# One-core Trainium2 kernel of two convolution layers: shorter preparation, a 67-column downsampling matmul, earlier first coefficients and sigmoid table, another bank for the second norm's bias

## Chip, cores and metric

One Trainium2 chip (trn2), one core. The metric is device microseconds of one execution, as the median of several runs.

## What is computed

The input is (16, 64, 128, 128) in float32; both layers keep that shape.

```
# layer 0
y = x + bias;  y = repeat 2x in both directions;  y = conv_same(y, up_filter 12x12)
y = where(y >= 0, y, 0.2 * y) * sqrt(2)
y = conv_same(y, dn_filter 12x12);  y = mean over 2x2
# layer 1, per image and channel statistics
y = ln2d(x, ln1_w, ln1_b)                  # (x - mean) / sqrt(var + eps) * w + b over H, W
y = dwconv3(pw(y, pw1_w, pw1_b), dw_w, dw_b)   # 64 -> 128 channels, then 3x3 per channel
y = y[:64] * y[64:]
w = sigmoid(pw(mean(y), sca_w, sca_b));  y = pw(y * w, pw2_w, pw2_b)
x = x + beta1 * y
y2 = pw(ln2d(x, ln2_w, ln2_b), pw3_w, pw3_b);  y2 = pw(y2[:64] * y2[64:], pw4_w, pw4_b)
return x + beta2 * y2
```

## The kernel before, in words

The order of work is written out by hand for each engine and tied together with semaphores; nothing is scheduled by a planner. Each engine executes its own program in order.

**Preparation.** DVE checks whether both filters are products of a column and a row (`rank_known`), then makes two band matrices for PE (`band`, L1166 to L1175): for each of two axes it builds 13 masks over 512 columns (256 for the upsampling, 2 x 128 for the downsampling) from `tap_of` (L1170) and sums them with a reduction (L1173). POOL makes index tiles, nine products of the first pointwise weight with the nine taps (`tapped`, L555), sums of taps for the border corrections (`sum_taps`, `corr_o`, L560 to L573), edge masks (L577 to L586), and 15 copies of the bias (`bias_bc`, L590). PE transposes the products (L767 to L774), ACT copies them out (L979, L981; `taps_staged`). `bands_ready` and `taps_staged` release PE into the first layer.

**First layer.** 1024 images in 256 units of 4, as a software pipeline of phases `g` (`each_phase`): in phase g, x matmuls for units g and g-1 (`up_rows`, L668, into banks 0 and 7), z matmuls for unit g-2 (`up_cols`, L675), down rows for unit g-3 and down columns for unit g-4 (`down`, L683). The band is nonzero only in part of its columns: `up_*` streams UP_N = 134 of 256, `down` DOWN_N = 68 of 128, at the columns DOWN_AT = (0, 60). `down` splits its 128 output rows into two 64-wide column halves. A float32 matmul shows as two records. POOL adds the bias (L601), ACT copies x out of the bank (L990), scales z (L999) and copies the down rows (L1008), DVE takes the leaky maximum (L1229) and copies y (L1240), SP stores y in `l0_out`. From phase 32 on DVE also takes statistics of the stored output (`bn1`, L1294), by batches, up to batch 13. Four phases (256 to 259) empty the pipeline. After phase 256 DVE aggregates the statistics of batches 0 to 13 (`gather_first`, L1307), and PE exchanges the halves' sums (`swap_first`, L781) after phase 258.

**Between the layers.** DVE computes the norm coefficients of 14 batches (`coefs_first`, L1328 to L1340), with a square root on ACT (L1088), and picks those of batch 0 (`use_first`, L1344). ACT normalizes the first two chunks (`norm_chunk`, L1047), DVE casts chunk 0 to its high part (`split_half`, L1413), POOL forms the low part in four pieces (`split_lo`, L634), and PE may start the first convolution (L852).

**Second layer.** 16 batches in 32 slots of 4 x 128 pixels each in two halves; batch b's convolution (`conv_block`, L852 and L869) runs beside batch b-1's tail: the attention (PE L921, ACT sigmoid L1106, DVE `wbd2_b` L1487), the second pointwise (L888) in slots 1 to 8, the second norm (DVE L1374, PE L876, ACT L1060, DVE L1387 to L1397) in slots 9 to 11, then in slot 11 on DVE the scaled weights (`w3_rows_b` L1505, `w3_part` L1508 and L1510) and in slot 12 their bias (PE L932, DVE `bias3` L1514), and the third and fourth pointwise (`ffn_block`, L906 and L897) from slot 13 on, with `x2_hi` on ACT (L1067) and `x2_lo` on POOL (L643). The small matmuls of attention and second norm write to `spare`, bank 5, into which L906 writes too; so PE waits for `bias3` before L906 (`w3_ready`). Pass b has the convolution of batch b and the tail of batch b-1; pass 16 has a tail alone.

## Time and profile before

| | |
|---|---|
| median of 3 runs | 4174.08 us (4172.43 to 4174.68) |
| the profiled execution, its own time | 4172.07 us |
| its span in the profile | 4170.2 us |
| PE busy | 4007.3 us (96%) |
| DVE busy | 2624.5 us (63%) |
| ACT busy | 2442.8 us (59%) |
| POOL busy | 1407.3 us (34%) |
| first layer's first matmul | at 49.78 us |
| first convolution of the second layer | at 1613.55 us |

Times of rows are us from the span's start. PE is the matmul row of the tensor engine; its records are pipelined, so their durations overlap and busy time is no sign of peak rate. What counts is where PE sits idle, and what ended that wait.

### The profile page before, as it was taken

What the parts mean: (1) busy time and instruction counts of PE and PEld (TensorE: products, weight loads), DVE (VectorE), ACT (ScalarE), POOL (GpSimd) and SP (SyncE); (2) the same over time, 40 slices, a digit from 0 to 9 for tenths busy, and PEclk for the clock granted to TensorE, in tenths of its full rate; (3) what the DMA queues carried; (4) which work ended last, traced back from release to release, by engine and by line L of the source; (5) the groups of instructions that cost most, each with busy time, mean ns of one, the idle gap of its engine ahead of it and who ended that gap; (6) DMA issues with size and microseconds to landing.
All of it is one profiled execution on the core that took longest, in us unless ns stands there. A gap on an engine that the chain in (4) does not pass through costs nothing.

```text
span 4170.2 us, 129992 instructions
## 1 busy us (share of the span) xinstructions
PE 4007.3 (96%) x49344; PEld 3124.1 (75%) x49344; DVE 2624.5 (63%) x4568; ACT 2442.8 (59%) x3783; POOL 1407.3 (34%) x1125
## 2 busy tenths in 40 slices
PE   5999999999999998999999999999999999999995
PEld 5999999999999996666666666666666666666662
DVE  7566666666666665666666666666666666666666
ACT  3767777776777763364564564564564564564564
POOL 3111111111111113354454454454454454454441
PEclk8999999999999998999999999999999999999999
DMA  1354444444444445744544544544544544544532
GB/s 51 88 132 133 131 131 133 129 133 130 132 132 130 133 129 119 159 107 94 142 106 94 141 106 94 141 106 94 141 106 94 140 106 95 140 106 96 139 84 71
DMA packets 366305, 486.35 MB, mean 117 GB/s; under 512 B 30048, under 2 KB 292448, under 8 KB 341600
## 3 DMA queue, kind: packets, MB, share of 16 engines
q1 hardware_dynamic: 362928, 484.73, 47.1%
q8 instruction: 39, 0.64, 0.1%
q14 instruction: 90, 0.74, 0.1%
q10 hardware_dynamic: 3248, 0.24, 0.1%
HBM read 350.65 MB, written 134.22 MB: 116 GB/s over the span
## 4 chain that ended last, share of the span: by engine, by line
PE 81%; DVE 9%; issue 6%; ACT 4%; DMA 0%; DVEq 0%; POOL 0%; ACTq 0%; SPq 0%; POOLq 0%
PE bank L869 19%; PE bank L683 19%; PE bank L675 12%; PE bank L852 11%; PE bank L668 6%; PE bank L888 5%; PE bank L906 4%; PE bank L897 3%; DVE gate L1453 2%; DVE split L1413 2%; ACT t_gate L1055 1%; ACT t_gate L1078 1%; PE bank L858 1%; DVE t_out L1465 1%; DVE gate L1424 1%
## 5 line engine op out<-in xcount | busy, mean ns | idle before, releaser
L869 PE MATMUL bank<-split,w_hi 128*128 128x512 f32 x4608 | 1210.5, 408 | 0.0
L634 POOL TENSOR_TENSOR split<-rawc,split 64x640 fp32r<-64x640 f32 (+1 forms) x512 | 785.4, 1534 | 822.9 <-DVE split L1413 784.4
L869 PEld LDWEIGHTS bank<-split,w_hi 128*128 128x128 f32 x4608 | 834.9, 190 | 189.9 <-issue 19.6
L1229 DVE TENSOR_TENSOR gate<-gate,bank 128x512 f32<-128x512 f32 x1024 | 635.2, 682 | 529.0 <-ACT gate L999 528.8
L1055 ACT ACTIVATE t_gate<-bank,col_o 64x512 f32<-64x512 f32 x512 | 350.2, 684 | 926.7 <-PE bank L869 922.2
L1424 DVE SCALAR_TENSOR_TENSOR gate<-bank,col_o,t_gate 64x512 f32<-64x512 f32 x512 | 380.6, 743 | 798.5 <-ACT t_gate L1055 740.3
L683 PE MATMUL bank<-t_out,gate 128*64 128x68 f32 x24576 | 800.4, 225 | 2.8 <-DVE gate L1229 1.3
L683 PEld LDWEIGHTS bank<-t_out,gate 128*64 128x64 f32 x24576 | 763.7, 137 | 35.8 <-DVE gate L1229 2.4
L675 PE MATMUL bank<-t_out,res 64*128 64x134 f32 x8192 | 772.7, 278 | 0.0
L675 PEld LDWEIGHTS bank<-t_out,res 64*128 64x128 f32 x8192 | 722.2, 187 | 18.4 <-issue 0.2
L601 POOL TENSOR_TENSOR res<-res,rawc 128x512 f32<-128x512 f32 x256 | 266.2, 1040 | 1262.7 <-PE bank L668 1254.3
L852 PE MATMUL bank<-split,w_lo 64*128 64x512 f32 x4608 | 602.2, 401 | 17.8 <-POOL split L634 17.8
L668 PE MATMUL bank<-t_out,res 64*128 64x134 f32 x4096 | 578.0, 282 | 19.9 <-DVEq L1175 19.9
L852 PEld LDWEIGHTS bank<-split,w_lo 64*128 64x128 f32 x4608 | 444.9, 185 | 173.3 <-issue 64.1
L643 POOL TENSOR_TENSOR part<-res,part 128x512 fp32r<-128x512 f32 x256 | 328.6, 1284 | 654.4 <-ACT part L1067 649.9
L1008 ACT ACTIVATE gate<-bank 128x512 f32<-128x512 f32 x512 | 306.0, 598 | 408.3 <-PE bank L683 408.3
L999 ACT ACTIVATE gate<-bank 128x512 f32<-128x512 f32 x1024 | 531.4, 625 | 1.5 <-PE bank L675 1.3
L668 PEld LDWEIGHTS bank<-t_out,res 64*128 64x128 f32 x4096 | 505.9, 188 | 20.3 <-DVEq L1175 20.1
L1078 ACT ACTIVATE t_gate<-bank,bias 64x512 f32<-64x512 f32 x512 | 349.3, 682 | 219.1 <-PE bank L906 212.6
L1453 DVE SCALAR_TENSOR_TENSOR gate<-bank,bias,t_gate 64x512 f32<-64x512 f32 x512 | 382.8, 748 | 61.0 <-ACT t_gate L1078 55.4
L906 PEld LDWEIGHTS bank<-part,w_part 64*128 64x128 f32 x1536 | 127.7, 185 | 255.7 <-issue 194.4
L990 ACT ACTIVATE res<-bank 128x512 f32<-128x512 f32 x512 | 278.1, 595 | 68.3 <-PE bank L668 67.8
(141 smaller groups left out, 3198.4 us busy)
## 6 DMA issues: line engine op xcount, KB each, us to landing
rawc<-l_out SPq DMA_DIRECT2D x192, 576.0 KB, 7.5
res<-in_x SPq DMA_DIRECT2D x256, 256.0 KB, 3.0
l_out<-res SPq DMA_DIRECT2D x256, 256.0 KB, 2.3
stage<-l_out SPq DMA_DIRECT2D x512, 128.0 KB, 2.9
res<-l_out SPq DMA_DIRECT2D x128, 512.0 KB, 7.0
out_y<-t_out SPq DMA_DIRECT2D x256, 256.0 KB, 3.1
rawc<-l_out SPq DMA_DIRECT2D x64, 544.0 KB, 7.1
stage<-in_L_conv_pw_w ACTq DMA_DIRECT2D x4, 32.0 KB, 3.2
```

The source lines that it names most:

```text
L634: pool.tensor_tensor(low, rawc[lanes, slot, half * HALF_ROWS + lo:half * HALF_ROWS + hi, :], low, ALU.subtract).then_inc(split_done, 1)
L668: return nc.tensor.matmul(X_BANKS[i][:, m * UP + at:m * UP + at + UP_N], biased[rows, slot, 2 * i + m, :], band[rows, 0, at:at + UP_N], st ...
L675: return nc.tensor.matmul(Z_BANKS[2 * i + c][:, m * UP + at:m * UP + at + UP_N], s1[rows, par, 2 * i + m, c * P:(c + 1) * P], band[rows, 1 ...
L683: mm = nc.tensor.matmul(acc[cols:cols + TILE, at:at + DOWN_N], data[:, cols:cols + TILE], band[:, a, UP + k * P + at:UP + k * P + at + DOW ...
L852: nc.tensor.matmul(CONV_BANKS[(i + half) % 4][:, :], w_lo[lanes, t, :], window(lanes, half, t), start=(t == 0), stop=False, skip_group_che ...
L869: mm = nc.tensor.matmul(acc[:, :], w_hi[:, t, :], window(slice(0, P), i % 2, t), start=False, stop=(t == 8), skip_group_check=True)
L999: nc.scalar.activation(z[:, k, i, c, :, :].rearrange("p m u -> p (m u)"), Z_BANKS[2 * i + c][:, :], ACT.Copy, scale=SLOPE).then_inc(z_scal ...
L1055: nc.scalar.activation(t_gate[:, i % 2, :], CONV_BANKS[i % 4][C:P, :], ACT.Identity, bias=col_o[C:P, 2:3]).then_inc(tgate_ready, 1)
L1078: nc.scalar.activation(t_gate2[to, j % 2, :], bank[5 + half][of, :], ACT.Identity, bias=bias3[of, 1:2]).then_inc(tgate2_ready, 1)
L1229: nc.vector.tensor_tensor(zc, zc, Z_BANKS[2 * i + c][:, :], ALU.max).then_inc(z_ready, 1)
L1424: nc.vector.scalar_tensor_tensor(out=gate[lanes, at * N:(at + 1) * N], in0=CONV_BANKS[i % 4][0:C, :], scalar=col_o[0:C, 2:3], in1=t_gate[: ...
L1453: ins = nc.vector.scalar_tensor_tensor(out=gate2[lanes, j % 2, :], in0=bank[5 + half][lanes, :], scalar=bias3[lanes, 0:1], in1=t_gate2[lan ...
```

## The change

1. Two new index tiles, `reach_tap`, hold only the columns that are streamed: UP_N + 2 x DOWN_N = 268. POOL writes them ahead of its other index tiles. DVE masks those 268 columns and sums the 13 masks with five additions, each band with its own increment of `bands_ready`; PE waits for the second band only ahead of its first z matmul.
2. DOWN_N goes from 68 to 67 and DOWN_AT to (0, 61).
3. POOL: the 15 bias copies stand ahead of the nine products, the tap sums are made three at a time, and the edge masks move behind the first layer's loop.
4. `gather_first`, `coefs_first` and `use_first` work on batch 0 alone, in phase 256; ACT takes the square root in phase 256, and normalizes chunk 0 in phase 257 and chunk 1 in phase 258; DVE casts chunk 0 in phase 258. Batches 1 to 13 are aggregated behind the layer, their coefficients follow in slot 4 of batch 0.
5. Behind the second norm's square root ACT runs a sigmoid on one column into `attn_warm`.
6. The second norm's small matmuls write bank 3 (`norm_bank`); PE waits for `w3_part` only (`4 * b - 1`), and the wait for `bias3` stands in ACT's `ffn_block`.

```diff
-    DOWN_N = W // 2 + 4
+    DOWN_N = W // 2 + 3
...
+        REACH = UP_N + 2 * DOWN_N
+        reach_tap = sb("reach_tap", [P, REACH], I32)
...
+        norm_bank = bank[3]
...
+            for k in range(2):
+                lo = UP_N + k * DOWN_N
+                pool.iota(reach_tap[:, lo:lo + DOWN_N], [[-2, DOWN_N]], base=PAD_LO + P * k - 2 * DOWN_AT[k],
+                          channel_multiplier=1).then_inc(reach_index, 1)
+            for half in range(2):
+
+                pool.wait_ge(reach_index, 2 + half)
+                pool.iota(reach_tap[TILE * half:TILE * half + TILE, 0:UP_N], [[-1, UP_N]],
+                          base=PAD_LO + 1 - UP_AT[half] + P * half, channel_multiplier=2).then_inc(reach_index, 1)
+            pool.wait_ge(reach_index, 4)
...
+            pool.wait_ge(filt_landed, 48)
+            for b in range(1, B):
+                pool.tensor_copy(bias_bc[:, b, :], bias_bc[:, 0, :]).then_inc(bias_spread, 1)
+            if B > 1:
+                pool.wait_ge(bias_spread, B - 1)
...
+            taps = dwc[:, :].rearrange("p (r q) -> p r q", q=3)
+            lines = colsum[:, 0:6].rearrange("p (k n) -> p k n", n=3)
+            for k, of in enumerate((lambda n: taps[:, :, n], lambda n: taps[:, n, :])):
+                prep(nc.gpsimd.tensor_tensor(lines[:, k, :], of(0), of(1), ALU.add))
+                prep(nc.gpsimd.tensor_tensor(lines[:, k, :], lines[:, k, :], of(2), ALU.add))
+            for k in range(2):
+                prep(nc.gpsimd.tensor_scalar(corr_o[:, 2 * k:2 * k + 2], lines[:, k, 0:3:2], col_o[:, 1:2], -1.0,
+                                             ALU.mult, ALU.mult))
+                prep(nc.gpsimd.tensor_scalar(corr_o[:, 4 + 2 * k:6 + 2 * k], taps[:, 2 * k, 0:3:2], col_o[:, 1:2],
+                                             None, ALU.mult))
             for at in (32, 64):
...
-                                          band[:, a, UP + k * P + at:UP + k * P + at + DOWN_N],
+                                          band[:, a, UP_N + k * DOWN_N:UP_N + (k + 1) * DOWN_N],
...
+                    if isinstance(u, int) and u == 0 and i == 0 and c == 0:
+                        pe.wait_ge(bands_ready, 2)
...
             def phase_and_swap(g, k, live):
                 phase(g, k, live)
-                if isinstance(g, int) and g == UNITS + 2:
-                    swap_first(0, 0, EARLY)
+                if isinstance(g, int) and g == UNITS:
+
+                    pe.wait_ge(s1_out, UNITS * 2)
+                    swap_first(0, 0, 1)
...
-                nc.tensor.matmul(spare[:, 0:2], swap[:, :], mv[:, :], start=True,
+                nc.tensor.matmul(norm_bank[:, 0:2], swap[:, :], mv[:, :], start=True,
...
+                    if isinstance(b, int) and b == 0 and i == COEFS_AT:
+                        swap_first(1, 1, EARLY)
...
-                            pe.wait_ge(w3_ready, 4 * b)
+                            pe.wait_ge(w3_ready, 4 * b - 1)
...
+            def phase_and_first(g, k, live):
+                phase(g, k, live)
+                if isinstance(g, int) and g == UNITS:
+                    sqrt_first(0, 0, 1)
+                if isinstance(g, int) and g == UNITS + 1:
+                    act.wait_ge(ln1_ready, 1)
+                    norm_chunk(0, 0)
+                if isinstance(g, int) and g == UNITS + 2:
+                    norm_chunk(0, 1)
...
+                nc.scalar.activation(attn_warm[:, :], col[:, SCAB:SCAB + 1], ACT.Sigmoid)
...
+                if j == 0:
+
+                    act.wait_ge(w3_ready, b * 4 + 4)
...
+                    if isinstance(b, int) and b == 0 and i == COEFS_AT:
+                        sqrt_first(1, 1, EARLY)
...
-            dve.wait_ge(tap_index, 12)
+            dve.wait_ge(reach_index, 4)
             for a in range(2):
-                for lo, hi, f in ((0, UP, 0), (UP, BAND, 1)):
+                for lo, hi, f in ((0, UP_N, 0), (UP_N, REACH, 1)):
                     for t in range(PAIRS):
-                        ins = nc.vector.tensor_scalar(masked[:, t, lo:hi], tap_of[:, lo:hi], float(t),
+                        ins = nc.vector.tensor_scalar(masked[:, t, lo:hi], reach_tap[:, lo:hi], float(t),
                                                       pairs[:, 2 * f + a, t:t + 1], ALU.is_equal, ALU.mult)
                     prep(ins)
-                prep(nc.vector.tensor_reduce(band[:, a, :], masked[:, :, :].rearrange("p t o -> p o t"),
-                                             AX.X, ALU.add))
-            dve.sem_inc(bands_ready, 1)
-
+
+                for n in (6, 3):
+                    prep(nc.vector.tensor_tensor(masked[:, 0:n, :], masked[:, 0:n, :], masked[:, n:2 * n, :], ALU.add))
+                nc.vector.tensor_tensor(masked[:, 0, :], masked[:, 0, :], masked[:, 1, :], ALU.add)
+                prep(nc.vector.tensor_tensor(masked[:, 2, :], masked[:, 2, :], masked[:, 12, :], ALU.add))
+                prep(nc.vector.tensor_tensor(band[:, a, :], masked[:, 0, :], masked[:, 2, :], ALU.add))
+                dve.sem_inc(bands_ready, 1)
 
             dve.wait_ge(pe_prep, 10)
             for s in range(2):
...
+            def first_coefs():
+                coefs_first(0, 0, 1)
+                use_first(0)
+
+            def first_split():
+                dve.wait_ge(pads_zeroed, 1)
+                for half in range(2):
+                    split_half(0, 0, half)
+
...
                 def phase_and_stats(g, k, live):
+                    if isinstance(g, int) and g == UNITS:
+                        gather_first(stats1, 0, 1)
                     phase(g, k, live)
                     if isinstance(g, int) and g < OUT_PARTS:
                         weights_out(g)
                     if isinstance(g, int) and g == UNITS:
-                        gather_first(stats1, 0, EARLY)
+                        first_coefs()
+                    if isinstance(g, int) and g == UNITS + 2:
+                        first_split()
                 each_phase(dve, phase_and_stats, bn1)
...
+            gather_first(stats1, 1, EARLY)
+            dve.wait_ge(mv1_ready, 2)
...
+                    if isinstance(b, int) and b == 0 and i == COEFS_AT:
+                        coefs_first(1, 1, EARLY)
```

The order of three places, before and now. First DVE at the program's head: the end of the filter check, then the bands (`masked` lies in the tile named gate, `band` in t_out).

```order
L1157 SCALAR_TENSOR_TENSOR stage<-stage 128x288
L1161 TENSOR_REDUCE fits<-stage 128x1
L1163 CAST is_rank<-fits 128x1
L1170 TENSOR_SCALAR gate<-tap_of,pairs 128x256 x26
L1173 TENSOR_REDUCE t_out<-gate 128x512
L1170 TENSOR_SCALAR gate<-tap_of,pairs 128x256 x26
L1173 TENSOR_REDUCE t_out<-gate 128x512
L1181 TENSOR_SCALAR wsca<-bank 128x64 x2
```

now:

```order
L1204 TENSOR_REDUCE fits<-stage 128x1
L1206 CAST is_rank<-fits 128x1
L1213 TENSOR_SCALAR gate<-reach_tap,pairs 128x134 x26
L1218 TENSOR_TENSOR gate<-gate 128x1608
L1218 TENSOR_TENSOR gate<-gate 128x804
L1219 TENSOR_TENSOR gate<-gate 128x268
L1220 TENSOR_TENSOR gate<-gate 128x268
L1221 TENSOR_TENSOR t_out<-gate 128x268
L1213 TENSOR_SCALAR gate<-reach_tap,pairs 128x134 x26
L1218 TENSOR_TENSOR gate<-gate 128x1608
L1218 TENSOR_TENSOR gate<-gate 128x804
L1219 TENSOR_TENSOR gate<-gate 128x268
```

The masks are 134 wide instead of 256, and each reduction became five additions.

PE at the end of the first layer, phases 256 to 259 (L668 and L675 are now L686 and L693, L683 is L701, the swap L781 is L801):

```order
L668 MATMUL bank<-t_out,res 128x134
L675 MATMUL bank<-t_out,res 128x134 x12
L683 MATMUL bank<-t_out,gate 64x68 x48
L675 MATMUL bank<-t_out,res 128x134 x16
L683 MATMUL bank<-t_out,gate 64x68 x96
L781 MATMUL bank<-mv,swap 128x28
L683 MATMUL bank<-t_out,gate 64x68 x16
```

now:

```order
L686 MATMUL bank<-t_out,res 128x134
L693 MATMUL bank<-t_out,res 128x134 x12
L701 MATMUL bank<-t_out,gate 64x67 x48
L801 MATMUL bank<-mv,swap 128x2
L693 MATMUL bank<-t_out,res 128x134 x16
L701 MATMUL bank<-t_out,gate 64x67 x112
```

The swap matmul moved from behind phase 258 to behind phase 256, and has one batch's two columns instead of 28.

ACT in the loop over batches, the slot with the attention's sigmoid and the one with the second norm's square root (L1106 and L1060, now L1147 and L1105):

```order
L1055 ACTIVATE t_gate<-bank,col_o 64x512
L1106 ACT_TABLE_LOAD
L1106 ACTIVATE attn<-bank,col 128x1
L1052 REGISTER_ALU
L1055 ACTIVATE t_gate<-bank,col_o 64x512
```

```order
L1055 ACTIVATE t_gate<-bank,col_o 64x512
L1060 ACT_TABLE_LOAD
L1060 ACTIVATE lnt<-lnt 128x1
L1045 REGISTER_ALU
L1047 ACTIVATE rawc<-rawc,ln1ab 128x2304
```

now:

```order
L1100 ACTIVATE t_gate<-bank,col_o 64x512
L1147 ACTIVATE attn<-bank,col 128x1
L1097 REGISTER_ALU
L1100 ACTIVATE t_gate<-bank,col_o 64x512
L1097 REGISTER_ALU
L1100 ACTIVATE t_gate<-bank,col_o 64x512
```

```order
L1100 ACTIVATE t_gate<-bank,col_o 64x512
L1105 ACT_TABLE_LOAD
L1105 ACTIVATE lnt<-lnt 128x1
L1107 ACT_TABLE_LOAD
L1107 ACTIVATE attn_warm<-col 128x1
L1011 REGISTER_ALU
L1013 ACTIVATE rawc<-rawc,ln1ab 128x2304
```

The sigmoid has no table load ahead of it any more; a load and a sigmoid on one column follow the square root, ahead of the normalization.

## Rows read from the trace of the kernel before

**Rows 1.** The page: the chain that ended last by engine, and one group of matmuls.

```profile
PE 81%; DVE 9%; issue 6%; ACT 4%; DMA 0%; DVEq 0%; POOL 0%; ACTq 0%; SPq 0%; POOLq 0%
...
L683 PE MATMUL bank<-t_out,gate 128*64 128x68 f32 x24576 | 800.4, 225 | 2.8 <-DVE gate L1229 1.3
```

**Rows 2.** Who waited for whom: us in total, times, longest us.

```profile
PE bank L888 <- DVE wbd_b L1487: 17.3, 16, 1.3
...
PE bank L906 <- DVE bias L1514: 13.8, 16, 1.0
```

**Rows 3.** Timeline, first 52 us: start, us, engine, line, op [idle before, releaser].

```profile
9.57 7.28 POOL L555 TENSOR_SCALAR gate<-stage,dwc 128x128 f32<-128x128 f32 x9 [3.39 <-DMA stage<-in_L_conv_sca_w]
...
12.14 7.47 DVE L1170 TENSOR_SCALAR gate<-tap_of,pairs 128x256 f32<-128x256 int32 x26
...
16.95 4.06 PE L767 MATMUL bank<-stage,gate 128*128 128x128 f32 x18 [16.95 <-POOLq L557]
...
19.64 11.39 DVE L1173 TENSOR_REDUCE t_out<-gate 128x512 f32<-128x6656 f32 x1
...
26.89 0.19 POOL L573 TENSOR_TENSOR col_o<-col_o 128x1 f32<-128x1 f32 x1
...
28.34 1.54 PE L774 MATMUL bank<-stage 64*128 64x64 f32 x6
...
33.30 3.79 POOL L590 COPY rawc<-rawc 128x64 f32<-128x64 f32 x15
...
49.78 5.64 PE L668 MATMUL bank<-t_out,res 64*128 64x134 f32 x26 [19.89 <-DVEq L1175]
...
51.46 0.23 DVE L1191 CAST w_hi<-t_gate 128x128 fp32r<-128x128 f32 x1 [1.16 <-issue]
```

**Rows 4.** Timeline, 10.3 to 11.3 us: DVE and POOL side by side.

```profile
10.31 0.46 DVE L1153 SCALAR_TENSOR_TENSOR stage<-stage 128x288 f32<-128x288 f32 x1
10.32 0.92 POOL L555 TENSOR_SCALAR gate<-stage,dwc 128x128 f32<-128x128 f32 x1
```

**Rows 5.** Timeline of PE, within one phase of the first layer.

```profile
1002.41 0.27 PE L675 MATMUL bank<-t_out,res 64*128 64x134 f32 x1
...
1003.21 0.27 PE L675 MATMUL bank<-t_out,res 64*128 64x134 f32 x1
1003.41 3.11 PE L683 MATMUL bank<-t_out,gate 128*64 128x68 f32 x96
```

**Rows 6.** Timeline, 1580 to 1645 us: the seam between the layers.

```profile
1581.20 6.39 DVE L1307 BATCH_NORM_AGGREGATE mv<-gate 128x2 f32<-128x96 f32 x14
...
1584.31 3.12 PE L683 MATMUL bank<-t_out,gate 128*64 128x68 f32 x96
...
1602.60 4.40 ACT L1047 ACTIVATE rawc<-rawc,ln1ab 128x2176 f32<-128x2176 f32 x2 [1.26 <-DVE ln1ab L1344]
...
1606.27 13.19 POOL L634 TENSOR_TENSOR split<-rawc,split 64x512 fp32r<-64x512 f32 x8 [40.16 <-DVE split L1413]
...
1613.55 4.21 PE L852 MATMUL bank<-split,w_lo 64*128 64x512 f32 x18 [17.83 <-POOL split L634]
```

**Rows 7.** Timelines at 2204 to 2207 us: the attention in pass 4.

```profile
2204.56 1.28 ACT L1106 ACT_TABLE_LOAD   x1
...
2204.84 1.93 POOL L634 TENSOR_TENSOR split<-rawc,split 64x640 fp32r<-64x640 f32 x1 [10.91 <-DVE split L1413]
...
2206.15 0.71 DVE L1487 TENSOR_SCALAR wbd_b<-wbd,attn 128x128 f32<-128x128 f32 x1 [0.65 <-ACT attn L1106]
```

**Rows 8.** Timelines of DVE: the same line in pass 15 and in pass 16.

```profile
3924.96 1.02 DVE L1487 TENSOR_SCALAR wbd_b<-wbd,attn 128x128 f32<-128x128 f32 x1 [3.37 <-ACT attn L1106]
...
4077.19 0.29 DVE L1487 TENSOR_SCALAR wbd_b<-wbd,attn 128x128 f32<-128x128 f32 x1 [1.36 <-ACT attn L1106]
```

**Rows 9.** Timeline, 2261 to 2264 us: from `w3_part` to the third pointwise.

```profile
2261.11 0.29 DVE L1510 TENSOR_TENSOR w_part<-w_rows_b,w_part 128x128 fp32r<-128x128 f32 x1
...
2263.66 0.50 PE L906 MATMUL bank<-part,w_part 64*128 64x512 f32 x2 [0.86 <-DVE bias L1514]
```

More of the change, by code:

```diff
@@ L620, in _, with where @@
             by_rank(pool, separable, general)
+            def where(dst, n):
+                return nc.gpsimd.tensor_scalar(dst, part_of[:, 0:1] if dst.shape[-1] == 1 else part_of[:, :],
+                                               float(n), None, ALU.is_equal)
+            prep(where(edge_top[:, :], 0))
+            prep(where(edge_bottom[:, :], 1))
+            for dst, corners in ((edge_top, (4, 5)), (edge_bottom, (6, 7))):
+                for at, n in zip((0, W - 1), corners):
+                    prep(where(colsum[:, 7:8], n))
+                    prep(nc.gpsimd.tensor_tensor(dst[:, at:at + 1], dst[:, at:at + 1], colsum[:, 7:8], ALU.add))
+            for r in range(BLOCK_ROWS):
+                for s in range(2):
+                    prep(where(edge_cols[:, r, s:s + 1], 2 + s))
             pool.memset(split[:, :, :, 0:W + 2:W + 1].bitcast(F32), 0.0).then_inc(pads_zeroed, 1)
@@ L668, in up_rows @@
                 return nc.tensor.matmul(X_BANKS[i][:, m * UP + at:m * UP + at + UP_N], biased[rows, slot, 2 * i + m, :],
-                                        band[rows, 0, at:at + UP_N], start=(m == 0 and half == 0),
+                                        band[rows, 0, 0:UP_N], start=(m == 0 and half == 0),
                                         stop=(half == 1), skip_group_check=True)
@@ L780, in swap_first @@
                 pe.wait_ge(mv1_ready, n + 1)
-                nc.tensor.matmul((bank[7], spare)[n][:, 16:16 + 2 * (hi - lo)], swap[:, :],
+                nc.tensor.matmul((bank[7], spare, spare)[n][:, 16:16 + 2 * (hi - lo)], swap[:, :],
                                  mv1[:, lo:hi, :].rearrange("p b s -> p (b s)"), start=True,
@@ L1468, in add_ffn @@
                                                op0=ALU.mult, op1=ALU.add).then_inc(sum_ready, 1)
-            coefs_first(0, 0, EARLY)
-            use_first(0)
-            dve.wait_ge(pads_zeroed, 1)
-            for half in range(2):
-                split_half(0, 0, half)
+            gather_first(stats1, 1, EARLY)
+            dve.wait_ge(mv1_ready, 2)
             def batch(b, conv, tail, nxt):
```

126 lines of the change are left out of this document (55 added, 71 removed).

## The prediction

> **What bounds the kernel now.** I read the page first: the chain that ended last and the costliest group of matmuls [rows 1]. The chain lies on PE for 81%, and the 24576 records of the narrow downsampling matmul (L683) stood idle 2.8 us in all, so in the first layer PE is never kept waiting and a shorter matmul shortens the kernel. Then the waits, for the few us in which PE does wait in the second layer: 17.3 us for `wbd2_b` and 13.8 us for `bias3`, 16 times each [rows 2]. Then the timeline where nothing yet or nothing more covers a wait: the first 52 us, in which PE starts the first layer only at 49.78 [rows 3], and the seam between the layers, where PE waits 17.83 us for POOL [rows 6]. Of 4170.2 us those places hold what this change can get.
>
> **Preparation.** Before, DVE starts the bands at 12.14 and PE follows at 49.78: two rounds of 26 masks (7.47 us) and one reduction (11.39 us) [rows 3]. A mask of 256 columns costs 7.47/26 = 0.287 us; one of 134 about half, 0.16 us, so 4.2 us a round. The reduction becomes five additions over 1608, 804 and three times 268 elements; at the mask's 1.1 ns an element that is 3.6 us, with hand-overs 4.2 us. A round falls from 18.9 to 8.4 us. The first bands are there at 20.5 us, the second at 29, so they stop being last; POOL is late next. It gets four iotas more (about 0.9 us) and the 15 bias copies (3.79 us, until 37.1 before) ahead of its nine products, which start at about 11.1 instead of 9.57 and by themselves end at 18.4. The sums behind them, 17.0 to 27.1 us before, are 13 instructions instead of about 38, 0.265 us each: 3.5 us. PE's matmuls L767 take 4.06 us behind the products, L770 to L774 another 2.8 us behind sums and products (27.08 to 29.88), the branch 1.16 us as on DVE at 51.46 [rows 3]. With no collision: 18.4 + 4.1 + 2.8 + 1.2 = 26.5 us.
>
> There is a collision. The reduction left POOL alone: its small sums ran beside it. An addition with both inputs in SBUF does not: POOL's product at 10.32 took 0.92 us against 7.28/9 = 0.81 with its gap, and DVE had such an instruction in flight from 10.31 [rows 4]. The new additions of the first round (1.7, 0.85 and 0.3 us) meet POOL's last two products and its first sums; I charge 2.1 us to POOL, for PE at 28.6, and between 26.5 and 29.8. The second round ends then near 31, still ahead of PE's first z matmul, some 5 us after its start. Gain 49.8 - 28.6 = **21.2 us** (20 to 23.3).
> The Trainium skill says, in "SBUF — State Buffer", section "Who interferes with whom", that a VectorE instruction with two SBUF inputs excludes a GpSimd instruction that reads SBUF for its whole length, and that `tensor_reduce` never contends. This speaks against swapping the reduction for additions, and the rows agree as far as they go. By that rule the gain is the 21.2; without it 23.3.
>
> **67 columns.** Two L683 matmuls for the two column halves run side by side. A pair of L675 (134 columns) starts every (1003.21 - 1002.41)/7 = 0.114 us; 48 pairs of L683 with 68 columns take 3.11 us, less the last record's 0.22 us: 0.061 us a pair with the stalls [rows 5]. So 66 columns are worth about 0.054 us, one column 0.8 ns a pair. 12288 pairs: **10.2 us** (0 to 11). Nothing hides behind these, by the 2.8 us of idle time [rows 1]. What might take the place is the weight load: L767 (18 records, 128 columns streamed, 128 loaded) and L774 (6 records, 64 streamed, 128 loaded) both keep 0.22 us a record [rows 3], so a load costs as much per column as a stream and the longer one counts. The down matmuls load 64 columns and stream 68, then 67; three columns remain.
>
> **The seam.** Now the batch-0 coefficients wait for all 14 aggregations (6.39 us, from 1581.20), the end of the layer and a branch; ACT normalizes at 1602.60, POOL starts 3.67 us later and PE 7.28 us after that, at 1613.55 [rows 6]. In the new order one aggregation stands ahead, the swap matmul comes a phase and a half earlier, behind the block before the one at 1584.31, and the coefficients are ready near 1585, while PE runs that one. ACT is delayed some 0.5 us by the square root (its table load stands ahead of the wait, in a gap) and PE by as much. ACT gets to the first chunk after the last copy of that block, near 1588.7, if PE's block ends at 1588. The same 3.67 us, of which DVE's copy of y takes some, and 7.28 us, and 0.6 us for that copy: 1600.3. Gain **13.3 us** (9 to 15.5). Price on the way: the 2.2 us normalization stands ahead of ACT's copy of the last down_rows, so PE's last two blocks shift by about 1.5 us; they end near 1594, before POOL is done, and cost nothing. The 13 other aggregations (5.9 us) follow on DVE until about 1603.5, and chunk 1's casts until 1606.3; DVE's first gate is due at 1607, PE needs chunk 1 at 1616, POOL has it by 1611. The second swap matmul in batch 0 costs PE **0.4 us**.
>
> **Sigmoid table.** In the loop the load takes 1.28 us, and from its start to DVE's `wbd2_b` it is 1.59 us with the sigmoid; DVE sat idle for 0.65 us of it [rows 7]. That looks like 0.65 us a pass, but `wbd2_b` took 0.71 us and ended 0.09 us after POOL's piece of 2204.84 to 2206.77; with POOL quiet it takes 0.29 us [rows 7, 8]. In 12 of the 16 passes with a tail (3 to 14) the row looks like this, with DVE's idle time and the duration adding up to 1.35 us each time. Started 0.65 us sooner it still meets the same piece and ends with it. So these 12 give **0**. In passes 2 and 15 DVE has been idle 3.37 us and the duration of 1.02 us says that POOL's piece began only shortly before [rows 8]; the earlier start slips in ahead of it: 1.1 us each. Pass 1 keeps its load (the table in place is the square root's), and pass 16 gives 0.6 us. In all **2.8 us** (0 to 10.6, the latter if all 12 gave 0.65).
>
> **Bias bank.** PE's `w3_part` matmul waits 0.86 us for `bias3`, itself behind two casts and a gate; `w3_part` was done at 2261.11 + 0.29 = 2261.40, 2.26 us before PE began at 2263.66 [rows 9]. With `bias3` in bank 3 and its wait on ACT, PE needs only `w3_part`. But the early table load stands ahead of ACT's normalization and the gate after it: about 1.45 us later, and with it `w3_part`, at 2262.85. PE is free at 2262.8. Gain 0.75 us in 15 passes, 0.4 us in the last: **11.6 us** (-3 to 13.8). Behind it: ACT's `t_gate2` starts 0.6 us later, DVE catches up in its 1 to 3 us of idle time, and POOL's pieces end about 0.1 us before PE wants them.
> A row on the table load alone: ACT's sigmoid starts at once behind it. The Trainium skill ("ScalarE: Activation LUTs", "What ACT_TABLE_LOAD costs") adds a drain of about 1.38 us to every switch, 2.66 us in all. The row with 1.28 and 1.59 us disagrees; by the rule the added load would throw the bias gain away, which is rival 3.
>
> **Sum.** 21.2 + 10.2 + 13.3 - 0.4 + 2.8 + 11.6 = 58.7 us. The profiled execution took 4172.07 us (span 4170.2): 4113.4. The median of the runs is 2.0 us above it: **4115.4 us**, 1.4% less.
>
> **Rivals.**
> 1. *The narrower matmul gives nothing* (the load or a fixed cost per pair binds, or 67 is streamed like 68). For it: 0.061 us holds 4 ns beyond the 0.057 of 68 columns. Against it: L774 and L767. 4125.6. Chance 0.10.
> 2. *The sigmoid gain is real*: DVE takes its turn in the middle of POOL's piece or the pieces shift. 12 x 0.65 = 7.8 us more: 4107.6. Against it: the sum of 1.35 us in every such pass. 0.10.
> 3. *The early table load costs ACT more than its 1.28 us*: another 1.4 us on ACT puts `w3_part` 0.6 us later than the old start. The bias term turns from 11.6 to about -9, the sum to 38.1: 4136. Against it: the sigmoid's start in [rows 7]. 0.05.
> 4. *The seam gives half*: ACT's two normalizations between the last copies starve PE until after 1597, or the casts collide with POOL's pieces; 6 us less: 4121.4. 0.10.
> 5. *Slower.* Streams now begin at odd columns (134 + 67 = 201) and write PSUM from column 61. If such a stream ran below one column per step, each of 12288 pairs would cost more. Place: PE, all of the first layer. The other terms give 48.5 us, so from 3.9 ns a pair more than now the kernel stands still; if the 6144 odd pairs cost half as much again (+28 ns), it is 172 us less 48.5: 4298. Nothing in the trace has an odd start, L675's 134 columns from 122 and 0 are even; nor is there a sign of packing. 0.03.
>
> **The numbers.** The forecast with its own bounds has 0.62: 4107 to 4121. The range takes in rivals 1, 2 and 4 and leaves out 3 and 5: 4102 to 4128. Runs here agree within about 0.2%, 8 us, which is what can be told from no change; all cases but the fifth lie further below. Faster 0.95, within it 0.02, slower 0.03.
>
> **What would show it.** PE's first L693 at 27 to 29.5 us and POOL's last sum near 24.6. The phase, L693 block to L693 block, 40 ns shorter. PE's first convolution 11 us or so after the last matmul of the block at 1584, instead of 26. `wbd2_b` in passes 3 to 14 starting earlier, yet ending with POOL's piece, and PE's 1.1 us of idle time there unchanged. No wait of PE for `bias3`, and a short one for `w3_part` or none. I am wrong on a term if its wait is gone and the next one is as long; on the whole if the phase gets longer.

## The result: 44.8 us faster, 14 us less than forecast

| | before | after |
|---|---|---|
| median, us | 4174.38 (4 runs, 4172.43 to 4175.98) | 4129.56 (4 runs, 4127.52 to 4133.00) |
| ratio, 95% interval | | 0.9894 (0.9878 to 0.9909) |
| profiled execution, span | 4172.07, 4170.2 | 4130.76, 4128.0 |

The forecast was 4115.4 us, its range 4102 to 4128: the result lies outside, 1.6 us above. In the traces the change gave 42.2 us of span where 58.7 were forecast.

The page after. First the chain, then the group of the down matmuls (records | busy us, mean ns of one | idle before):

```profile
PE 81%; DVE 8%; issue 6%; ACT 4%; DVEq 0%; ACTq 0%; POOL 0%; DMA 0%; SPq 0%; POOLq 0%
...
L701 PE MATMUL bank<-t_out,gate 128*64 128x67 f32 x24576 | 798.5, 223 | 2.2 <-ACT gate L1045 2.2
```

L701 is the down matmul, L683 in [rows 1]. It is narrower by a column, but 24576 of them are busy 798.5 us as against 800.4, and PE waits 2.2 us ahead of them in all. A mean of overlapping records says little about their pace; the phase says it (below).

The waits of PE that answer to [rows 2], us in total, times, longest:

```profile
PE bank L910 <- DVE wbd_b L1546: 14.0, 14, 1.2
...
PE bank L928 <- DVE w_part L1571: 2.4, 13, 0.2
```

The wait for `bias3` is gone (13.8 us before); in its place is one for `w_part`, 2.4 us. The one for `wbd2_b` keeps its 1.1 to 1.2 us in passes 3 to 14 and is gone in two, as forecast.

**Where the time went, stretch by stretch**, from the starts of PE's matmuls in the two traces (us; a pass runs from one attention matmul to the next):

```
                                            before    after   gained  forecast
span start to first layer's first matmul     49.78    29.93    19.9     21.2
first layer: 67 columns                                         0.5     10.2
end of the first layer and seam                                14.4     13.3
first convolution to pass 1                 116.67   117.01    -0.3     -0.4
15 passes                                  2345.79  2335.19    10.6     13.4
last pass                                    87.22    90.59    -3.4      1.0
```

The second and third lines share the stretch from the first layer's first matmul to the first convolution (1563.76 before, 1548.87 after). Up to phase 253 of 256 the two traces run at one pace but for 0.5 us; that much is put down to the columns and the rest to the seam. The stretch took 1548.25 to 1550.14 us in the traces with 67 columns, so 0.5 us is not told apart from nothing.

**Preparation.** Timeline after, start and duration:

```profile
11.43 7.18 POOL L576 TENSOR_SCALAR gate<-stage,dwc 128x128 f32<-128x128 f32 x9
...
12.55 5.59 DVE L1213 TENSOR_SCALAR gate<-reach_tap,pairs 128x134 f32<-128x134 int32 x26
18.17 2.92 DVE L1218 TENSOR_TENSOR gate<-gate 128x1608 f32<-128x1608 f32 x2
...
18.79 1.31 POOL L583 TENSOR_TENSOR colsum<-dwc 128x3 f32<-128x3 f32 x1 [0.18 <-POOL gate L576]
20.19 0.96 POOL L584 TENSOR_TENSOR colsum<-colsum,dwc 128x3 f32<-128x3 f32 x1
21.22 0.39 POOL L583 TENSOR_TENSOR colsum<-dwc 128x3 f32<-128x3 f32 x1
...
25.71 0.69 POOL L595 TENSOR_SCALAR col_o<-colsum,col_o 128x1 f32<-128x1 f32 x1
26.50 0.80 PE L790 MATMUL bank<-stage 128*128 128x128 f32 x2 [3.58 <-POOLq L597]
...
29.93 5.61 PE L686 MATMUL bank<-t_out,res 64*128 64x134 f32 x26 [0.73 <-issue]
```

PE's start has the cause that was forecast, POOL's sums; at 29.93 us it lies just above the 29.8 that the prediction allowed. (The sign "PE's first L693 at 27 to 29.5" names the wrong line: L693 is the z matmul, which starts 5 us later; the first matmul of the layer is L686.) The collision is plain: two sums of 3 elements take 1.31 and 0.96 us beside DVE's additions (L1218), the next 0.39. POOL ends at 26.4 instead of 24.6. The masks take 0.215 us each, not 0.16. In the ten profiled runs of kernels with this preparation (three with other numbers of columns) PE started at 29.35 to 30.98, so 19.9 is near the upper end of what it gives.

**The seam.** Timeline after:

```profile
1561.13 0.38 PE L801 MATMUL bank<-mv,swap 128*128 128x2 f32 x2
...
1564.26 3.12 PE L701 MATMUL bank<-t_out,gate 128*64 128x67 f32 x96
...
1567.91 2.19 ACT L1013 ACTIVATE rawc<-rawc,ln1ab 128x2176 f32<-128x2176 f32 x1
...
1572.44 6.21 POOL L652 TENSOR_TENSOR split<-rawc,split 64x512 fp32r<-64x512 f32 x4 [20.79 <-DVE split L1407]
...
1578.80 1.65 PE L874 MATMUL bank<-split,w_lo 64*128 64x512 f32 x6 [5.52 <-POOL split L652]
```

The block at 1564.26 is the one at 1584.31 in [rows 6]; the first convolution comes 11.42 us after that block's end where 11 were forecast, and 26 before. PE's wait for POOL fell from 17.83 to 5.52 us.

**A pass.** ACT in pass 4, then the start of the third pointwise, after:

```profile
2218.27 0.20 ACT L1105 ACTIVATE lnt<-lnt 128x1 f32<-128x1 f32 x1 [0.41 <-DVE lnt L1470]
2218.49 1.28 ACT L1107 ACT_TABLE_LOAD   x1
2219.78 0.20 ACT L1107 ACTIVATE attn_warm<-col 128x1 f32<-128x1 f32 x1
2219.89 2.30 ACT L1013 ACTIVATE rawc<-rawc,ln1ab 128x2304 f32<-128x2304 f32 x1
...
2225.30 0.29 DVE L1571 TENSOR_TENSOR w_part<-w_rows_b,w_part 128x128 fp32r<-128x128 f32 x1
...
2225.64 0.97 PE L928 MATMUL bank<-part,w_part 64*128 64x512 f32 x6 [0.18 <-DVE w_part L1571]
...
2232.94 2.97 POOL L652 TENSOR_TENSOR split<-rawc,split 64x640 fp32r<-64x640 f32 x2 [0.16 <-POOL part L661]
...
2236.04 2.16 PE L874 MATMUL bank<-split,w_lo 64*128 64x512 f32 x16
```

The early table load and its sigmoid hold ACT for 1.48 us, and normalization, gate, `w_part` and POOL's splits come that much later. PE now takes off behind `w_part` with 0.18 us of idle time (0.86 before, behind `bias3`). The first low-part convolution of the next chunk, some 10 us later, starts right behind POOL, 0.13 us after 2235.91; counted from L928 it starts 0.11 us later than before, and ends 0.21 us later.

### The profile page after: what moved, and what is told of

Same layout as the page of the kernel before. It is cut to its first block, busy times and chain, and to the rows that moved or that the text cites. A ratio compares the mean times of both kernels' runs of the same rounds, so it can differ in the third digit from the quotient of the medians.

```text
span 4128.0 us, 130030 instructions
## 1 busy us (share of the span) xinstructions
PE 4015.4 (97%) x49346; PEld 3121.3 (76%) x49346; DVE 2615.0 (63%) x4586; ACT 2447.0 (59%) x3801; POOL 1407.3 (34%) x1104
## 4 chain that ended last, share of the span: by engine, by line
PE 81%; DVE 8%; issue 6%; ACT 4%; DVEq 0%; ACTq 0%; POOL 0%; DMA 0%; SPq 0%; POOLq 0%
PE bank L891 19%; PE bank L701 19%; PE bank L693 13%; PE bank L874 11%; PE bank L686 6%; PE bank L910 5%; PE bank L928 5%; PE bank L919 3%; DVE gate L1515 2%; DVE split L1407 1%; ACT rawc L1013 1%; ACT t_gate L1100 1%; ACT t_gate L1128 1%; PE bank L880 1%; DVE t_out L1527 1%
## 5 line engine op out<-in xcount | busy, mean ns | idle before, releaser
L701 PE MATMUL bank<-t_out,gate 128*64 128x67 f32 x24576 | 798.5, 223 | 2.2 <-ACT gate L1045 2.2
L701 PEld LDWEIGHTS bank<-t_out,gate 128*64 128x64 f32 x24576 | 762.3, 136 | 35.4 <-issue 1.5
L693 PE MATMUL bank<-t_out,res 64*128 64x134 f32 x8192 | 772.2, 278 | 0.4 <-DVE gate L1275 0.4
L693 PEld LDWEIGHTS bank<-t_out,res 64*128 64x128 f32 x8192 | 721.6, 187 | 18.4 <-issue 0.5
L686 PE MATMUL bank<-t_out,res 64*128 64x134 f32 x4096 | 578.0, 282 | 0.7 <-issue 0.7
L661 POOL TENSOR_TENSOR part<-res,part 128x512 fp32r<-128x512 f32 x256 | 328.6, 1283 | 649.1 <-ACT part L1114 644.6
L686 PEld LDWEIGHTS bank<-t_out,res 64*128 64x128 f32 x4096 | 505.8, 188 | 1.1 <-issue 1.1
L928 PEld LDWEIGHTS bank<-part,w_part 64*128 64x128 f32 x1536 | 128.7, 187 | 245.7 <-issue 198.2
```

The lines of the kernel that those rows point to most:

```text
L686: return nc.tensor.matmul(X_BANKS[i][:, m * UP + at:m * UP + at + UP_N], biased[rows, slot, 2 * i + m, :], band[rows, 0, 0:UP_N], start=(m ...
L693: return nc.tensor.matmul(Z_BANKS[2 * i + c][:, m * UP + at:m * UP + at + UP_N], s1[rows, par, 2 * i + m, c * P:(c + 1) * P], band[rows, 1 ...
L701: mm = nc.tensor.matmul(acc[cols:cols + TILE, at:at + DOWN_N], data[:, cols:cols + TILE], band[:, a, UP_N + k * DOWN_N:UP_N + (k + 1) * DO ...
```

## The experiments

For a pass I give three numbers, means over passes 3 to 14: *gap*, from the start of the convolution matmul ahead of the first FFN matmul (the third pointwise, L928) to that one; *rest*, from there to the next attention matmul; and *attention*, from the attention matmul to the second pointwise, in pass 2. Before: 1.27, 93.64, 6.18. After: 0.58, 93.87, 4.74. With every run, the kernel before ran on the same chip; its medians were 4172.94, 4173.22 and 4171.54 us in the three groups below.

### First group: the early table, the bank, the columns

**table_back** takes the early sigmoid out.

```diff
                 nc.scalar.activation(lnt[:, 4:5], lnt[:, 3:4], ACT.Sqrt).then_inc(std_ready, 1)
-                nc.scalar.activation(attn_warm[:, :], col[:, SCAB:SCAB + 1], ACT.Sigmoid)
```

> The changed kernel without its early sigmoid, so that ScalarE loads that table where it did before. Theory A (the early load is a cost in most passes: with the sigmoid it holds ScalarE for 1.48 us ahead of the normalization of a chunk, so ScalarE's gates, VectorE's w_part and POOL's split come 1.5 us later): PE's idle time ahead of the first FFN matmul falls from 0.58 to about 0.24 us and the rest of a pass from 93.87 to 93.65 us, 0.56 us in each of 15 passes = 8.4 us; lost are 1.4 us in passes 2 and 15 and 0.6 us in pass 16. Together 4129.6 - 8.4 + 3.4 = 4124.6 us. Theory B (the term of the prediction: nothing in passes 3 to 14, 2.8 us in the rest): 4132.4 us, with 0.58 us unchanged. Separate from both: if TensorE's low clock in the first 6 us of the tail goes away too, 2 to 3 us less under either.

4126.04 us (4125.74 to 4127.90), ratio 0.9888 (0.9873 to 0.9903). Gap 0.32, rest 93.62, attention 6.19; 15 passes take 2331.4 us instead of 2335.1. Theory A held: each pass gets back 0.26 + 0.25 us, passes 2 and 15 lose 1.4 and 1.3. The table that was to bring 2.8 us cost about 3.7 in the passes. The intervals of the two ratios overlap; the split by stretch does not rest on them.

**table_late** puts that sigmoid elsewhere.

```diff
-                nc.scalar.activation(attn_warm[:, :], col[:, SCAB:SCAB + 1], ACT.Sigmoid)
...
                     nc.scalar.activation(t_out[:, o // 2 % 2, o % 2, :], t_out[:, o // 2 % 2, o % 2, :],
                                          ACT.Identity, bias=col[:, OUTB:OUTB + 1]).then_inc(outb_ready, 1)
+                if j == 6:
+                    nc.scalar.activation(attn_warm[:, :], col[:, SCAB:SCAB + 1], ACT.Sigmoid)
```

> The early sigmoid moved to the seventh FFN block of a pass, after the output bias of that block. Theory A: the 0.56 us in each of 15 passes comes back (8.4 us), and passes 2, 15 and 16 keep their 3.4 us: 4121.2 us, the idle time ahead of the first FFN matmul near 0.24 us. Theory B (where the load stands does not matter): 4129.6 us. A third way: 1.48 us of ScalarE inside the FFN blocks holds up a gate that PE waits for, up to 1.5 us in each of 15 passes: up to 4143 us.

4113.45 us (4111.89 to 4114.88), ratio 0.9857 (0.9842 to 0.9872): 16 us below the changed kernel, and 8 below what theory A gave. Gap 0.32, attention 4.75 as expected, but rest 93.11, 0.51 us less than with the table merely put back. The timelines at the same place of pass 8, table_back first:

```profile
2882.65 1.27 POOL L661 TENSOR_TENSOR part<-res,part 128x512 fp32r<-128x512 f32 x1 [1.98 <-ACT part L1112]
2883.05 2.29 DVE L1405 CAST split<-rawc 128x1280 fp32r<-128x1280 f32 x2
...
2888.48 0.74 PE L928 MATMUL bank<-part,w_part 64*128 64x512 f32 x4 [0.54 <-DVE gate L1513]
```

and table_late:

```profile
2877.10 1.28 ACT L1134 ACT_TABLE_LOAD   x1
2878.08 1.56 DVE L1407 CAST split<-rawc 128x1280 fp32r<-128x1280 f32 x2
...
2879.19 1.59 POOL L661 TENSOR_TENSOR part<-res,part 128x512 fp32r<-128x512 f32 x1 [3.49 <-ACT part L1112]
```

Without the late load POOL's subtraction (L661) starts 0.40 us ahead of DVE's two casts and they take 2.29 us; everything behind them on DVE is 0.73 us late, and PE waits 0.54 us for a gate. With it ACT hands POOL its work 1.5 us later. The two still overlap, but now POOL comes in when the casts have run for 1.11 us: the casts take 1.56 us, and it is POOL's subtraction that grows, from 1.27 to 1.59. The Trainium skill ("SBUF — State Buffer", "Who interferes with whom") says that a cast may take the port pair that VectorE shares with GpSimd, and that whoever issues first keeps it for the whole instruction. The trace agrees: 2.29 us of casts behind POOL against 1.56 ahead of it.

**bank_back** undoes the bank of the coefficients alone; PE waits for `bias3` again, and ACT's wait for it goes.

```diff
-        norm_bank = bank[3]
+        norm_bank = spare
...
-                            pe.wait_ge(w3_ready, 4 * b - 1)
+                            pe.wait_ge(w3_ready, 4 * b)
```

> The changed kernel with the coefficients and the bias sum back in the bank of the FFN's first half, and PE's wait for the bias restored. Theory A: in the changed kernel VectorE makes the bias 2.2 us after w_part, and w_part is already 1.5 us late because of the early table load, so PE's idle time ahead of the first FFN matmul is not the 1.25 us of the kernel before but 0.58 + 2.2 = 2.8 us; POOL's 0.22 us is absorbed: 2.0 us in each of 15 passes, 4129.6 + 30 = 4160 us. Theory B (the two edits don't touch each other): the idle time is 1.25 us as in the kernel before, 0.69 us in each of 15 passes, 4140.0 us.

4168.43 us (4165.76 to 4169.74), ratio 0.9988 (0.9979 to 0.9997). Gap 2.78 as theory A had it; rest 93.6 in some passes and 95.1 in others, which is the rest of the 39 us, and which neither theory had. In this kernel PE waits so:

```profile
PE bank L928 <- DVE bias L1572: 35.5, 15, 2.4
```

The 95.1 has a cause in the trace. In six passes (2, 3, 5, 8, 10 and 12) the granted clock falls to 0.50 (1.2 GHz) about when PE takes up work behind the wait of 2.4 us, and these are the six with a rest of 95.1 to 95.2. The 4 us around and behind that point in pass 2, then in pass 4, where it does not fall (the columns are explained under tail_busy; the clock is the third number from the end):

```profile
1918.00:1922.00 4.00, 3.45 (x18) 2.72 (x20) 2.20 (x7) 1.72 (x3) 3.76 (x3) 0.57 0.00 0
...
2237.00:2241.00 4.00, 3.83 (x28) 2.91 (x29) 2.29 (x7) 2.00 (x3) 3.61 (x4) 1.00 0.00 0
```

With the 0.9 us of idle time of the kernel before, no pass lost its clock there.

**cols64**: `DOWN_N = W // 2`, which leaves out the taps of three output columns.

> The changed kernel with 64 columns for each down matmul instead of 67: it leaves out the taps of three output columns that reach over the middle. Theory F (a matmul of this shape has a floor of 30.5 ns that its columns don't set): pairs stay at 61.0 ns, 4129.6 us. Theory C (the columns count, and an odd number or an odd first column ate the gain of 67): 3 columns fewer and even again, 0.417 ns a column x 24576 matmuls = 31 us less, 4099 us, and more if odd costs something by itself.

4122.88 us (2 runs), ratio 0.9881 (0.9862 to 0.9899). The first layer is 6.3 us shorter, where theory C wanted 31. A block of 96 matmuls:

```profile
1003.58 3.08 PE L701 MATMUL bank<-t_out,gate 128*64 128x64 f32 x96
```

### Second group: why table_late gains, the tail, more columns

**delay_only** is table_back with two activations of no use at that place.

```diff
+                if j == 6:
+                    for k in range(2):
+                        nc.scalar.activation(idle[:, k, :].rearrange("p (a n) -> p a n", a=4), w_hi[:, 0:4, :].bitcast(F32),
+                                             ACT.Identity, bias=col[:, OUTB:OUTB + 1])
```

> The kernel of table_back (no early sigmoid) with two idle activations of 128x512, some 1.2 us of ScalarE, at the place where table_late has its table load. In table_late a pass lost 0.54 us more than with the table merely put back: VectorE's two casts after that place took 1.56 us instead of 2.29. Theory D (the delay alone does it: POOL's subtraction for the FFN starts later and no longer lies over the second cast): the casts take 1.56 us here too, the rest of a pass after the first FFN matmul is 93.1 us instead of 93.6, 0.5 us in each of 15 passes, and passes 2 and 15 stay as in table_back: 4126.0 - 7.7 = 4118.3 us. Theory T (it needs the table itself out of the way): 4126 us, casts 2.29 us. A third way: 1.2 us is too short a delay, the casts overlap in part, 4119 to 4126 us.

4117.91 us (4117.05 to 4118.65), ratio 0.9867 (0.9850 to 0.9883). Theory D on each count: gap 0.32, rest 93.04, attention in pass 2 6.20, and the casts:

```profile
2877.88 1.32 ACT L1135 ACTIVATE idle<-w_hi,col 128x512 f32<-128x512 f32 x2
2878.97 1.56 DVE L1409 CAST split<-rawc 128x1280 fp32r<-128x1280 f32 x2
```

So of table_late's 16 us some 8 have nothing to do with the table: work of no use on ACT, put where it lets DVE's casts start ahead of POOL, makes the kernel faster. One detail of theory D does not hold: POOL's subtraction still begins inside the second cast, at 2879.80, and takes 1.88 us here.

**cols72** and **cols80**: `DOWN_N = W // 2 + 8` and `+ 16`.

> The changed kernel with 72 columns for each down matmul instead of 67 (the added outputs are sums of zero weights). Theory F (a matmul here has a floor of about 30.5 ns, which 72 columns at 0.417 ns stay under: 30.0 ns): 30.5 to 30.9 ns, 4130 to 4140 us. Theory C (columns add): 5 x 0.417 = 2.1 ns for each of 24576, 4181 us.

> The changed kernel with 80 columns for each down matmul. Theory F (time is the larger of the floor and the columns): 80 x 0.417 = 33.3 ns, 2.8 ns more than now for each of 24576: 4199 us. Theory C (columns add to what a matmul costs anyway): 13 x 0.417 = 5.4 ns more, 4263 us.

4162.10 us (8 runs, ratio 0.9974, 0.9964 to 0.9985) and 4244.62 us (2 runs, 1.0171, 1.0150 to 1.0191). Both lie between the theories. The blocks of cols72 and of cols80:

```profile
1005.48 3.24 PE L701 MATMUL bank<-t_out,gate 128*64 128x72 f32 x96
```

```profile
1003.74 3.57 PE L701 MATMUL bank<-t_out,gate 128*64 128x80 f32 x96
```

Mean distance of two starts within a block, over the whole layer, and the median time from one block to the next:

```
columns          64      67      68 (before)   72      80
ns a matmul   30.17   30.50   30.57         31.86   35.13
us a phase    5.963   5.992   5.991         6.122   6.438
```

(A matmul is a record here, half of a pair.) The traces of before_bank and before_table, also with 68 columns, give 30.47 and 30.48 ns, so 67 and 68 columns are not told apart. From 72 to 80 a column costs 0.41 ns, what a column costs in the 134-wide matmuls of [rows 5] (0.114 us a pair of 134: 0.43). From 64 to 68 it costs 0.08 to 0.10. The curve bends between 68 and 72 columns: below, something that depends little on the columns keeps a matmul at 30 ns. Whether that is the load of 64 weights or a fixed cost of issue, these runs don't tell, as all have 64 weight columns. If the odd width or start (67, from 201) costs anything, it is about 0.1 ns a matmul, 2 or 3 us in all; rival 5 had 28 ns for every second pair.

**tail_busy** is table_late with matmuls of no use in the last pass.

```diff
+            def keep_busy(n):
+                for _ in range(n):
+                    nc.tensor.matmul(CONV_BANKS[0][:, :], w_hi[:, 0, :], split[:, 1, 1:1 + BLOCK_ROWS, 0:W],
+                                     start=True, stop=True, skip_group_check=True)
```

> The kernel of table_late with 95 or so matmuls of no use in the last pass, into a bank that the pass leaves idle, at places where PE waits: ahead of the attention's matmul, two behind each second matmul of the pass, 14, 9 and 6 between the last of those and the first FFN matmul, two ahead of each of the first five FFN blocks. Theory P (the granted clock falls to 0.50 in the tail because PE idles there, in 1 stretch of 6 and one of 17 to 27 us): the clock stays at 1.00 and the tail takes 83 to 86 us instead of 89.5: 4107 to 4110 us. Theory Q (the clock falls whatever PE does, or the waits of the tail are VectorE's and ScalarE's so that the clock costs nothing): 4113.5 us or, with the added matmuls in the way of real ones, up to 4120 us.

4112.80 us (4111.93 to 4114.41), ratio 0.9856: no gain. Stretches of the last pass; columns are busy time of PE, its weight loads, DVE, ACT and POOL with their counts, the granted clock, DMA share and GB/s. The changed kernel first:

```profile
4034.90:4038.90 4.00, 4.00 (x6) 1.51 (x6) 2.77 (x5) 0.00 (x0) 0.00 (x0) 0.60 0.76 203
4058.90:4062.90 4.00, 1.89 (x8) 1.77 (x10) 1.19 (x6) 1.83 (x4) 2.16 (x2) 0.50 0.01 2
4074.90:4078.90 4.00, 3.49 (x10) 1.23 (x10) 2.09 (x4) 2.61 (x4) 0.65 (x1) 0.50 0.00 0
```

then tail_busy, at like places and once later:

```profile
4018.00:4022.00 4.00, 4.00 (x14) 2.27 (x13) 3.93 (x7) 0.00 (x0) 0.00 (x0) 1.00 0.82 197
4042.00:4046.00 4.00, 3.38 (x18) 2.36 (x18) 3.21 (x6) 0.43 (x1) 2.58 (x2) 1.00 0.01 2
4074.00:4078.00 4.00, 3.47 (x10) 1.52 (x12) 2.82 (x4) 2.87 (x5) 1.38 (x2) 0.60 0.00 0
```

The clock can be held: 1.00 (2.4 GHz) for the first 60 us where the changed kernel has 1.2 GHz in 30.7 of them; it fell only some 17 us behind the last of the added matmuls. But PE then ran a block of the second pointwise in 1.33 us where DVE's pace is 1.25, and the last pass took 89.5 us as in table_late.

### Third group

**tail_busy2**: one added matmul instead of two in the second pointwise, 10 instead of 14 behind it, two ahead of all 16 FFN blocks.

> The kernel of tail_busy with fewer matmuls of no use where they were in the way (one instead of two behind each matmul of the second pointwise, 10 instead of 14 ahead of the statistics) and two ahead of all 16 FFN blocks instead of five. In tail_busy the clock stayed at 1.00 for the first 60 us of the tail, but PE ran a block of the second pointwise in 1.33 us where VectorE needs 1.25, and the clock fell once the added matmuls ended. If the low clock is what the tail loses: 84 to 86 us of tail instead of 89.5, 4107 to 4110 us. If the waits of the tail are VectorE's and ScalarE's anyway: 4112 to 4114 us.

4112.50 us (4109.14 to 4112.70), ratio 0.9856 (0.9841 to 0.9871). The last pass took 87.4 us in the trace, 2.1 less than in table_late, with two short dips of the clock left; the medians differ by 0.95 us, which the runs don't resolve. Inconclusive as to the size; the median lies in the range of the second expectation.

**before_table** adds the early sigmoid alone to the kernel before, **before_bank** the new bank and the moved wait alone. The edit of before_table:

```diff
+                nc.scalar.activation(attn_warm[:, :], col[:, SCAB:SCAB + 1], ACT.Sigmoid)
```

> The kernel before with the early sigmoid alone. Theory A (the early load pushes w_part, and the bias with it, 1.5 us later): PE's idle time ahead of the first FFN matmul goes from 1.25 to about 2.8 us, 15 x 1.53 = 23 us, the rest of a pass takes 0 to 1.5 us more, passes 2, 15 and 16 give back 3.4 us: 4173 + 20 to 4173 + 30, 4193 to 4203 us. Theory B (the prediction's term: 2.8 us gained, nothing else): 4170 us.

4200.37 us (4199.35 to 4203.62), ratio 1.0071 (1.0057 to 1.0085): alone, the early table makes the kernel 29 us slower, as theory A had it. Gap 2.78; the attention in passes 2 and 15 gains its 1.4 and 1.3 us. Seven passes have a rest some 1.5 us longer, the seven in which the granted clock falls to 0.50 behind PE's wait, as in bank_back.

> The kernel before with the coefficients and the bias sum in a bank of their own and nothing else. If the two edits are all that the FFN's start depends on: idle time ahead of the first FFN matmul 0.32 us as in table_back instead of 1.25, 0.93 us in each of 15 passes, 4173 - 14 = 4159 us. By the prediction's term (0.75 us a pass and 0.4 us): 4161.4 us.

4157.72 us (4156.12 to 4160.86), ratio 0.9967 (0.9955 to 0.9979), gap 0.32, 15 passes 2330.4 instead of 2345.7 us. That is the first expectation, 0.95 us in each of 15 passes. The bank alone is worth 15.3 us in the passes.

**pool_held**: `pool.wait_ge(bands_ready, 1)` ahead of the nine products.

> The changed kernel with POOL's nine scalings of the pointwise weight held back until VectorE has made the first band. If VectorE's masks of 134 columns are slow because POOL works beside them: 26 masks in 4.2 us (0.16 us each, the prediction's term) instead of 5.6, the first band 1.4 us earlier. If 0.215 us is their own time: 5.6 us again. Either way POOL's products, and with them the start of the first layer, come about 9 us later, some 4139 us.

4132.35 us (one run). DVE's first masks with POOL silent:

```profile
12.20 5.41 DVE L1214 TENSOR_SCALAR gate<-reach_tap,pairs 128x134 f32<-128x134 int32 x26
```

5.41 against 5.59 us: the masks' time is their own, 0.208 us each, and in this round POOL adds 0.007. (The second round took 5.68 us here and 7.14 in the changed kernel, off PE's path; the cause stays open.) That the kernel lost less than 9 us is one run's word: PE started 8.2 us later, and more than 5 of these came back in later stretches, 2.7 in the last pass.

## Why the prediction was wrong, step by step

- **67 columns: the step that failed**, 10.2 us forecast, 0.5 measured. It read L767 and L774 [rows 3], which load 128 weight columns, as proof that a load costs as much per column as a stream, and concluded that 64 loaded columns stay hidden under 67 streamed. The distance of two starts hardly falls below about 70 columns (30.5 to 30.6 ns at 68, 30.50 at 67, 30.17 at 64), and the phase did not get 40 ns shorter, but 2 ns at most. From 72 to 80 columns the slope is the 0.8 ns a pair and column of the prediction; the step was to carry it below the bend. Neither of its two rows has 64 weight columns, and L774 ran at half the granted clock of the down matmuls, 0.50 against 1.00 (columns as under tail_busy; the stretch of L774 in the kernel before, then one of down matmuls):

```profile
28.30:29.90 1.60, 1.58 (x7) 1.35 (x6) 1.60 (x1) 0.00 (x0) 1.18 (x6) 0.50 0.00 0
...
1003.40:1006.50 3.10, 3.10 (x100) 3.02 (x98) 2.87 (x6) 1.59 (x4) 0.00 (x0) 1.00 0.42 126
```

The 4 ns a pair that rival 1 pointed at were a sign, but a weak one: at 72 and 80 columns, where columns do count, 2.2 to 2.5 ns a pair beyond the columns are left too. Rival 1, with a chance of 0.10, is what happened, and by itself gives 4125.6. What keeps the matmul at 30 ns stays open. The odd width and start of rival 5 did no harm to speak of.

- **The last pass**, 1.0 us forecast, -3.4 measured: a cost that the prediction did not have at all. Its sigmoid came 0.6 us sooner, as forecast. Then PE's clock was low for some 7 us at the start and 24 later on, against none and 14 in the kernel before. table_back, without the early table, has the same (91.3 us), so that is not its cause. The other traces point to the clock itself. pool_held runs the changed kernel's last pass, instruction for instruction, and took 87.9 us with 17 us of low clock, against 90.6 with 31. So 2.7 us come and go without any change to that pass. In the four traces with 14 to 17 us of low clock (before, before_table, bank_back, pool_held) the last pass took 87.2 to 87.9 us, in the three with 24 to 27 us 88.8 to 90.4, in the five with 31 us 90.4 to 91.3; the two with added matmuls stand apart. tail_busy shows that matmuls in PE's idle time hold the clock up. Why it falls sooner in one execution than in another stays open; how the changed kernel fared here is in part luck.
- **The 15 passes**, 13.4 us forecast (11.2 bias, 2.2 table), 10.6 measured. The place and the sign of each piece were right: nothing in passes 3 to 14 from the table, 1.4 and 1.3 us in passes 2 and 15 (1.1 each forecast), `w_part` as the next to bind at 0.69 us a pass (0.75 forecast). What failed is the sentence that POOL's pieces end 0.1 us before PE wants them: they end 0.13 us before PE starts, which then is late, and 0.23 us a pass is given back. And the two terms were not added up right: the 1.48 us of ACT were booked as lessening the bank's gain, not as the table's price. With the bank alone 15.3 us are to be had (before_bank); the early table's own balance is -3.7 us beside the bank and -29 without it.
- **Preparation**, 21.2 forecast, 19.9 measured (18.8 to 20.4 over the ten traces): cause and order right, the size just outside its own 20 to 23.3. POOL's last sum was at 25.7 instead of 24.6. The masks were under-priced (0.16 for 0.21 us: half the columns are not half the time), which moved the additions that collide onto POOL's sums; with the bands off the path it cost no more than that.
- **The seam**, 13.3 forecast, 14.4 measured, the end of the first layer counted in: right, and rival 4 (half of it) did not come. Nor did rival 2: PE's wait for `wbd2_b` stayed.
- **Rival 3** had its direction right (ACT's early load is a cost) but not the mechanism: the load took 1.28 us as in [rows 7], not more. Its place is the price. Of the drain that the Trainium skill adds ("ScalarE: Activation LUTs", "What ACT_TABLE_LOAD costs") the row at 2219.78 shows none: the sigmoid starts 1.29 us after the load did.

The forecast's sum less 9.7 (columns), 4.4 (last pass), 2.8 (passes), 1.3 (preparation), plus 1.1 (seam) and 0.1 is 41.7 us, the span's 42.2 but for its ends.

The best version run is table_late (4113.45 us; tail_busy2 is not told apart from it): all of the change, with the table load where ACT has time.

## To carry to other kernels

Price a narrower matmul from rows of that very shape at two widths, not from the cost per column of another: these, with 64 weight columns, gain next to nothing below some 70 columns. And see at which clock the rows ran that a price is taken from. A load or warm-up that is moved early costs what stands behind it on its engine; first look for a place with slack on the way to everything that waits. When two engines get in each other's way, who starts first decides who pays: shifting POOL by 1.2 us (delay_only) to behind the start of DVE's casts was worth 8 us here, though the two still overlap.

## What the runs showed that I had not expected

- Work of no use (1.32 us of ACT a pass) made a kernel 8 us faster, by turning round the order of POOL and DVE: 2.29 us of casts became 1.56, and POOL's subtraction, with time to spare, 1.88 instead of 1.27.
- A wait of 2.4 us once a pass ended in a fall of the granted clock in six passes of 15 (bank_back) and in seven (before_table), at about 1.5 us each; one of 0.9 us in none.
- Two POOL sums of 3 elements took 1.31 and 0.96 us beside DVE's additions; the same instructions took 0.39 and 0.27 right after.
- POOL's nine products took 7.18 us in some kernels and 8.56 in others with the same preparation code, and PE's first products matmul came at 18.7 or 20.4 us; about half of it was made up before the first layer began, at 29.4 to 30.4 or at 30.5 to 31.0.
- A down matmul of 64 to 68 columns starts every 30.2 to 30.6 ns, of 72 every 31.9, of 80 every 35.1.
